# A fixed engine order planned again, with measured durations, tilings and clock activity, and TensorE's first dummy products on the identity

## The diff under test

Tasks and arithmetic are the same. The durations in the plan come from tables by kind of task (`SPANS`, and `MATMULS` with a second number for the activity counted for the clock) instead of a number at each task less a trim; `dense_of` is gone. The plan charges 0.2 us where TensorE goes from one tiling of its array to another, and 0.04 us more for a handover to TensorE. Issue times and landing times of transfers are given other values. The table `LATER` has new values. TensorE no longer waits at its start for `in_cw` and all constants, but for the identity; dummy products use the identity until the first task is done, and the plan may place them from 2.6 us. VectorE prepares its constants ahead of the first task that isn't of `ln1`.

```diff
-TRIM = {"vector": 0.08, "scalar": 0.1, "pool": 0.16}
-SETUP, TOK_LANDS, ROWS_LAND = 9.3, 12.0, 16.0
-HOP, DRAIN, SWITCH = 0.14, 0.06, 1.3
+BEGIN, SETUP, TOK_LANDS, CTX_LANDS, ROWS_LAND = 2.6, 8.7, 12.0, 11.6, 16.1
+HOP, DRAIN, SWITCH = 0.14, 0.2, 1.3
-TURNED = 4.0
+TURNED = 2.4
...
-FILL, WINDOW, ENOUGH, MUST, SLACK, MOST = 0.215, 3.4, 3.6, 3.4, 0.3, 6
+SPANS = {
+    "vector b_shift mh late": 0.33,
...
+MATMULS = {
+    "tensor b_scores_t mh late": (0.95, 0.549), "tensor b_turn_max mh late": (0.217, 0.233),
...
+FILL, FILLED, WINDOW, ENOUGH, MUST, SLACK, MOST = 0.215, 0.176, 3.413, 1.5, 1.12, 0.3, 6
+STEP, SILU, TILING, TO_TENSOR = 0.09, 0.17, 0.2, 0.04
...
-        us = max(us - self.trim.get(engine, 0.0), 0.1) if us and kind not in ("step", "silu") else us
+        name = kind_of(task)
+        self.active[task] = 0.117
+        if kind == "step":
+            us = STEP
+        elif engine == "tensor":
+            us, self.active[task] = MATMULS[name]
+        else:
+            us = SPANS.get(name, us)
...
-            return end[holder[b][1]] + HOP if holder[b][1] in end else None
+            return end[holder[b][1]] + HOP + TO_TENSOR if holder[b][1] in end else None
...
+                    if tiling_of(t) != tiling:
+                        start = max(start, free["tensor"] + TILING)
...
-                    self.work.append((begin, begin + count * FILL, count / 2))
-                self.work.append((start, start + self.us[t], dense_of(t)))
+                    self.work.append((begin, begin + count * FILL, count * FILLED))
+                self.work.append((start, start + self.us[t], self.active[t] + (count * 0.00182 if t[1] == "step" else 0.0)))
...
-ARRIVE = {"a1": 10.0, "a2": 18.0, "ca": 22.0, "mh": 26.0}
+ARRIVE = {"a1": 9.1, "a2": 20.0, "ca": 23.2, "mh": 25.8}
...
-    work = Plan(SETUP)
-    work.trim = TRIM
+    work = Plan(BEGIN)
...
-                eng.matmul(psum[:, bank, 0:P], cw[:, 0:P], cw[:, 0:P], start=True, stop=True)
+                eng.matmul(psum[:, bank, 0:P], operand[:, 0:P], operand[:, 0:P], start=True, stop=True)
...
-                    eng.wait_ge(cw_in, 16)
-                    eng.wait_ge(consts, 2 + 3 * BATCH)
+                    eng.wait_ge(consts, 2)
...
+                    operand = ident
                     for kind, a, n, p in ORDER["tensor"]:
                         if ("tensor", kind, a, n, p) in PLAN.idle:
-                            keep_busy(eng, banks, *PLAN.idle["tensor", kind, a, n, p])
+                            keep_busy(eng, banks, operand, *PLAN.idle["tensor", kind, a, n, p])
                         steps[kind](a, n, p)
+                        if operand is ident:
+                            eng.wait_ge(cw_in, 16)
+                            operand = cw
...
-                        if kind not in ("moments", "normalise") and not prepared:
+                        if a != "ln1" and not prepared:
```

More of the change, by code:

```diff
@@ L107 @@
-FILL, WINDOW, ENOUGH, MUST, SLACK, MOST = 0.215, 3.4, 3.6, 3.4, 0.3, 6
+    "clock lag None": 0.67, "clock load x": -12, "clock rows None": -3.55, "clock weights a1": 4.45,
+    "clock weights a2": 3.75, "clock weights ca": 2.29, "clock weights mh": 7.74, "pool b_bias lnq": -1.07,
+    "pool b_bias lnq late": -1.7, "pool b_bias lnu": 4.09, "pool b_bias lnu late": -0.1, "pool b_rstd ca_n": -1.38,
+    "pool b_rstd ca_n late": 0.91, "pool b_rstd lnq": 0.63, "pool b_rstd lnq late": 0.38, "pool b_rstd lnu": -0.05,
@@ new lines @@
+    "scalar b_hidden swiglu": 1.61, "scalar b_norm ca_n": -0.37, "scalar b_norm ca_n late": 1.66, "scalar b_norm lnq": 0.84,
+    "scalar b_norm lnu": 3.99, "scalar b_norm mlp_n": 2.8, "scalar b_normalise ca_n": 0.09,
+    "scalar b_normalise ca_n late": 0.19, "scalar b_normalise mlp_n": 2.1, "scalar b_queries ca": 0.19,
+    "scalar b_queries ca late": -0.85, "scalar b_queries mh": 1.63, "scalar b_squares ca_n": -0.08,
+    "scalar b_squares ca_n late": -0.59, "scalar compose None": -6.89, "scalar context_keys a2": 3.66,
@@ new lines @@
+    "scalar queries sa": -0.54, "scalar queries3 None": -0.7, "scalar silu None": 0.26, "scalar squares sa_n": 1.52,
+    "scalar values a1": -1.32, "scalar values sa": -1.43, "sync chunk drive": 1.4, "sync chunk geglu": -0.83,
+    "sync chunk late": 0.33, "sync chunk sa": 2.69, "sync load ctx": -2.59, "sync load tok": 0.21, "sync move None": -0.64,
+    "sync store None": -0.02, "sync turn a1": 0.19, "sync turn a2": 0.04, "tensor b_down swiglu": -0.75,
+    "tensor b_drive None": 0.24, "tensor b_drive None late": -0.21, "tensor b_hidden swiglu": -4.98,
@@ new lines @@
+    "tensor b_scores_t ca": -0.37, "tensor b_scores_t ca late": -2.2, "tensor b_scores_t mh": -1.89,
+    "tensor b_scores_t mh late": -11.48, "tensor b_turn_max ca": 0.47, "tensor b_turn_max ca late": -0.95,
+    "tensor b_turn_max mh": 2.25, "tensor b_turn_max mh late": -0.18, "tensor b_weigh ca": 2.1,
+    "tensor b_weigh ca late": 2.07, "tensor b_weigh mh": -1.83, "tensor b_weigh mh late": -0.07, "tensor base None": 6.66,
+    "tensor compose None": 0.9, "tensor context_keys a2": 0.62, "tensor context_keys ca": 3.44,
@@ new lines @@
+    "tensor scores a1": -0.32, "tensor scores sa": 0.01, "tensor scores3 None": -1.87, "tensor scores_t sa": 0.58,
+    "tensor step None": -11.87, "tensor turn3 None": -0.17, "tensor turn_max sa": 0.61, "tensor values a1": 2.02,
+    "tensor values sa": 0.81, "tensor weigh a1": -4.1, "tensor weigh sa": 0.95, "tensor weigh3 None": 6.48,
+    "vector b_hidden swiglu": 0.28, "vector b_hidden swiglu late": 0.94, "vector b_maxima ca": 2.97,
+    "vector b_maxima ca late": 1.86, "vector b_maxima mh": -0.05, "vector b_maxima mh late": -4.62,
@@ new lines @@
+    "vector probs a2": 0.41, "vector queries a1": -7.3, "vector queries a2": -1.77, "vector queries3 None": -0.02,
+    "vector residual a1": 0.69, "vector residual a2": -0.65, "vector residual geglu": -0.61, "vector round a2": -3.46,
+    "vector scale3 None": 1.25, "vector shift sa": 0.63, "vector state None": -0.22, "vector turn3 None": 2.17,
+    "vector values a1": 0.85, "vector values a2": 0.8,
+}
+SPANS = {
+    "vector b_shift mh late": 0.33,
+    "pool b_bias lnq": 0.68, "pool b_bias lnq late": 0.68, "pool b_bias lnu": 0.68, "pool b_bias lnu late": 0.68,
+    "pool b_masked mh": 2.7, "pool b_masked mh late": 2.7, "pool b_rstd ca_n": 0.5, "pool b_rstd ca_n late": 0.49,
+    "pool b_rstd lnq": 0.49, "pool b_rstd lnq late": 0.5, "pool b_rstd lnu": 0.5, "pool b_rstd lnu late": 0.5,
+    "pool b_rstd mlp_n": 0.49, "pool b_rstd mlp_n late": 0.5, "pool bias ln1": 1.21, "pool bias ln2": 1.22,
+    "pool bias ln3": 1.22, "pool bias3 None": 0.68, "pool blank None": 3.82, "pool probs a1": 1.01, "pool probs a2": 1.17,
+    "pool rstd ln1": 0.66, "pool rstd ln2": 0.65, "pool rstd ln3": 0.64, "pool rstd lnc": 0.5, "pool rstd sa_n": 0.65,
+    "pool rstd3 None": 0.5, "pool spread a1": 1.15, "pool spread a2": 0.57, "pool state None": 0.41,
+    "scalar b_drive None": 0.27, "scalar b_exps ca": 0.92, "scalar b_exps ca late": 0.92, "scalar b_exps mh": 0.49,
+    "scalar b_exps mh late": 0.19, "scalar b_hidden swiglu": 0.29, "scalar b_hidden swiglu late": 0.19,
+    "scalar b_norm ca_n": 0.52, "scalar b_norm ca_n late": 0.54, "scalar b_norm lnq": 0.72, "scalar b_norm lnu": 0.72,
+    "scalar b_norm mlp_n": 0.54, "scalar b_normalise ca_n": 0.42, "scalar b_normalise ca_n late": 0.41,
+    "scalar b_normalise mlp_n": 0.42, "scalar b_queries ca": 0.75, "scalar b_queries ca late": 0.75,
+    "scalar b_queries mh": 0.54, "scalar b_squares ca_n": 0.33, "scalar b_squares ca_n late": 0.31,
+    "scalar b_squares mlp_n": 0.33, "scalar compose None": 0.22, "scalar context_keys a2": 0.39,
+    "scalar context_keys ca": 0.74, "scalar context_keys mh": 0.45, "scalar context_values a2": 0.46,
+    "scalar context_values ca": 0.27, "scalar convert a2": 0.72, "scalar exp_table None": 0.11, "scalar exps a1": 2.11,
+    "scalar exps a2": 0.72, "scalar exps sa": 0.93, "scalar exps3 None": 1.74, "scalar hidden geglu": 0.38,
+    "scalar keys a1": 0.69, "scalar keys sa": 1.36, "scalar norm ln1": 0.92, "scalar norm ln2": 0.93,
+    "scalar norm ln3": 0.93, "scalar norm lnc": 0.62, "scalar norm sa_n": 0.75, "scalar normalise sa_n": 0.82,
+    "scalar outputs a1": 0.38, "scalar outputs a2": 0.38, "scalar outputs3 None": 0.29, "scalar queries a1": 0.69,
+    "scalar queries a2": 0.69, "scalar queries sa": 1.17, "scalar queries3 None": 0.19, "scalar silu_table None": 0.11,
+    "scalar squares sa_n": 0.72, "scalar values a1": 0.69, "scalar values ca": 0.41, "scalar values sa": 0.67,
+    "vector b_drive None late": 0.25, "vector b_hidden swiglu": 0.78, "vector b_hidden swiglu late": 0.32,
+    "vector b_maxima ca": 0.77, "vector b_maxima ca late": 0.76, "vector b_maxima mh": 0.38, "vector b_maxima mh late": 0.39,
+    "vector b_moments ca_n": 0.05, "vector b_moments ca_n late": 0.06, "vector b_moments lnq": 0.74,
```

(104 more changed lines are left out.)

106 lines of the change are left out of this document (40 added, 66 removed).

## The computation

```python
# layer 0: self-attention a1 and cross-attention a2, 16 heads, 8-bit fake quantisation of q, k, v and probabilities
x = x + attn(ln1(x), ln1(x));  x = x + attn(ln2(x), context);  x = x + geglu(ln3(x))     # 256 -> 2 x 1024 -> 256
# layer 1: sa (self), ca (cross), 16 heads, RMS norms, no quantisation
x = x + attn(sa_n(x), sa_n(x));  x = x + attn(ca_n(x), ctx);  x = x + swiglu(mlp_n(x))
# layer 2: cross-attention mh, 8 heads, then a recurrence over the 256 tokens
x = x + mha(ln(x), ln(context));  u = (ln(x) @ W_in + b_in) @ Bmat
state[t] = silu(state[t - 1] @ A.T) + u[t]         # width 64, t = 0 .. 255, one after the other
x = x + states @ Cmat + (mean(program_probs) @ W_prog.T + b_prog)
# layer 3: cross-attention on the context, 16 heads, softmax over the queries, then a layer norm
out = layernorm(x + attn3(x, context) @ Wfc + bfc) * gamma + beta
```

## The kernel as it stood

| | before |
|---|---|
| time, median of 3 | 456.68 us |
| the profiled execution, its time | 455.9 us |
| its span, slowest core (core 5) | 454.2 us (cores 444.7 to 454.2) |
| mean granted TensorE clock, 8 cores | 0.966 to 0.985 |
| TensorE busy | 392.0 us (86%) |
| VectorE busy | 259.8 us (57%) |
| ScalarE busy | 206.1 us (45%) |
| GpSimd busy | 80.7 us (18%) |
| share of the chain that ended last | TensorE 64%, VectorE 17%, ScalarE 8%, issue 5% |

### Profiler output for the unedited kernel

One profiled execution on the slowest core, in us unless ns is written; L12 is line 12 of the kernel. 1 busy time (PEld: TensorE's weight loads), 2 busy tenths in 40 slices (PEclk: granted clock), 3 DMA queues, 4 the chain that ended last, 5 costly groups with the idle time before them and its releaser, 6 DMA issues.

```text
span 454.2 us, 16293 instructions; the slowest of 8 cores (444.7 to 454.2 us)
## 1 busy us (share of the span) xinstructions
PE 392.0 (86%) x7120; PEld 278.5 (61%) x7120; DVE 259.8 (57%) x639; ACT 206.1 (45%) x697; POOL 80.7 (18%) x128
## 2 busy tenths in 40 slices
PE   0886867978898999968889999999998999999894
PEld 0664645866786778644678788765675544654442
DVE  1679898894773392293556653377593365210375
ACT  1275856664483414727562422342343343333691
POOL 5334442542242100000100101101200300100001
PEclk9996988988899999999999999999999999999998
DMA  7916444979335200000000000000000000000001
GB/s 181 275 74 116 88 76 102 246 152 208 114 91 151 75 1 1 23 1 2 1 4 4 1 6 3 4 5 3 5 4 4 4 3 4 3 4 4 1 2 47
DMA packets 31574, 23.81 MB, mean 52 GB/s; under 512 B 26486, under 2 KB 28432, under 8 KB 30864
## 3 DMA queue, kind: packets, MB, share of 16 engines
q1 hardware_dynamic: 31360, 21.73, 19.7%
q10 hardware_dynamic: 144, 1.05, 0.9%
HBM read 15.43 MB, written 0.52 MB: 35 GB/s over the span
## 4 chain that ended last, share of the span: by engine, by line
PE 64%; DVE 17%; ACT 8%; issue 5%; DMA 3%; POOL 1%; SPq 1%; DVEq 0%; ACTq 0%; POOLq 0%
PE psum L1508 31%; PE psum L1471 7%; PE psum L1513 5%; PE psum L1313 3%; PE psum L1484 3%; DVE nmax L2000 3%; ACT work L2511 3%; ACT work L2675 2%; PE psum L1322 2%; PE psum L1073 2%; DMA cw<-in_cw 2%; PE psum L1407 2%; DVE nmp L2018 2%; PE psum L1382 1%; DMA turned_late<-w 1%
## 5 line engine op out<-in xcount | busy, mean ns | idle before, releaser
L1508 PE MATMUL psum<-w_l 128*32 128x128 f32 (+3 forms) x2464 | 112.9, 282 | 2.3 <-issue 1.8
L2657 ACT ACTIVATE scanned<-psum 64x2 f32<-64x2 f32 x255 | 42.6, 167 | 91.4 <-PE psum L1508 90.2
L1508 PEld LDWEIGHTS psum<-scanned,a_pad 128*32 128x32 f32 x1032 | 38.5, 108 | 51.4 <-ACT scanned L2657 45.5
L1508 PEld LDWEIGHTS psum<-w_l 128*32 128x32 f32 x2464 | 63.9, 110 | 4.9 <-issue 3.8
L1508 PE MATMUL psum<-scanned,a_pad 128*32 128x2 f32 (+1 forms) x1032 | 59.8, 182 | 1.2 <-issue 0.5
L1073 PE MATMUL psum<-cw 128*128 128x128 f32 x212 | 34.1, 307 | 20.8 <-DMA cw<-in_cw 11.6
L1073 PEld LDWEIGHTS psum<-cw 128*128 128x128 f32 x212 | 28.9, 209 | 26.5 <-DMA cw<-in_cw 11.6
L2511 ACT ACTIVATE work<-psum,nbias,qs 128x256 f32<-128x256 f32 x64 | 35.1, 567 | 5.4 <-DVE w L2092 2.6
L1240 POOL TENSOR_TENSOR brstd<-bms,half 128x1 f32<-128x1 f32 x16 | 8.9, 553 | 160.8 <-DVE bms L2123 103.5
L1471 PE MATMUL psum<-hT,w_l 128*128 128x256 f32 x128 | 30.5, 394 | 0.0
L2000 DVE TENSOR_REDUCE nmax<-psum 128x4 f32<-128x1024 f32 (+1 forms) x24 | 25.7, 1071 | 3.4 <-PE psum L1366 3.4
(11 more groups left out here) (243 smaller groups left out, 702.5 us busy)
## 6 DMA issues: line engine op xcount, KB each, us to landing
w_l<-in_w_l SPq DMA_DIRECT2D x14, 512.0 KB, 6.3
w_l<-in_w_l SPq DMA_DIRECT2D x3, 1024.0 KB, 13.1
w_l<-in_w_l ACTq DMA_DIRECT2D x1, 1024.0 KB, 8.3
w<-in_w_l SPq DMA_DIRECT2D x1, 1024.0 KB, 5.4
rows<-in_rows SPq DMA_DIRECT2D x1, 768.0 KB, 7.1
x_res<-in_x SPq DMA_DIRECT2D x2, 256.0 KB, 8.3
w_l<-x_res SPq DMA_DIRECT2D x4, 128.0 KB, 3.8
out<-work SPq DMA_DIRECT2D x4, 128.0 KB, 1.9
```

Source lines behind the costliest of these rows:

```text
L1508: mm = eng.matmul(out[cut], weights[:, cut], moving, start=start, stop=stop, skip_group_check=True)
L2657: eng.activation(G[0:STATE, :, n + 1], zs[s][0:STATE, n, :], ACT.Silu) \
```

## Expected

The prediction took the start, the layers up to 125 us (VectorE nearly full, TensorE's clock) and the scan's 255 dependent steps to set the time: 456.7 - 2.5 - 3.5 - 3 = 447.7 us, predicted as 448 us, range 438 to 458.

## On the chip

The edit cost 4.9% of the run time.

| | before | after |
|---|---|---|
| time, median of 5 runs | 456.35 us | 477.06 us (474.68 to 494.27) |
| ratio | | 1.0488, 95% interval 1.0419 to 1.0557 |
| profiled execution, its time | 455.9 us | 474.68 us |
| spans of the cores | 444.7 to 454.2 us | 457.7 to 472.9 us |
| mean granted TensorE clock | 0.966 to 0.985 | 0.899 to 0.963 |

The kernel is 20.7 us slower.

The account below looks back on a forecast made before the run.

Parts of the forecast that it names:

- The warm-up starts earlier and frees the first transposes: Kernel start: warm-up moves onto the identity, so the first transposes can begin near 11.8 us; about -2.5 us.
- Measured clock activity gives back a third of what 1.2 GHz costs: Layers up to 125 us: planning by measured activity gives back a third of 11 us clock cost, -3.5 us.
- Tasks placed better between the scan's steps: Scan: measured durations place tasks between steps better, giving back a quarter of 11.7 us, -3 us.
- The way to the other side: Layers up to 125 us, tail or start: six to eight misplaced 1 us waits make 463 us; slower 0.16.

## Looking back

### Why the prediction was wrong

The forecast was 448 us, faster; the kernel takes 477.06 us, 20.7 us more than before.

**The main cause is TensorE's granted clock, for about 12 of the 20.7 us: in every execution of the changed kernel at least one pair of cores has a mean clock near 0.90 or below, in the profiled one from a level of 0.81 that lasts about 160 us (from 19.5 to 179 us), and the slowest core is always one of those.** In the profiled execution that pair ends at 472.4 and 472.9 us and the others at 457.7 to 468.3 us, and the scan starts on it about 11 us later than on the others (303.5 and 302.4 us against a mean of 291.6). Whether the level comes depends on how TensorE's first work is placed, and runs in both orders show it. With the new order, the long warm-up and all planned gaps filled, the kernel took 460.38 us with all clocks above 0.96; without the 5 dummy products that close a gap of 1.27 us ahead of the first dense projection it took 480.20 us with all eight cores near 0.91. With the old order and the long warm-up it took 465.57 us with the gap open and 451.95 us with it closed. Each of these two comparisons goes across two chips, but each chip had one kernel with the gap open and one with it closed, and the level came with the open gap on both. The long warm-up isn't the only way to the level: the new order with the short warm-up took 478.62 us, with pairs near 0.90 again, and with the first gap alone closed three executions of four still had it.

A ladder of medians and of one undisturbed execution shows the sizes. Its steps come from different chips, on two of which the kernel before differed by 1.7 us, and the undisturbed execution is one of four, so they are sizes and no exact parts:

| from | to | us | what goes |
|---|---|---|---|
| the change, 477.06 | one execution of it with the first gap closed and no core at 0.81, 465.09 | 12.0 | 0.81 |
| 465.09 | all planned gaps filled, 460.38 | 4.7 | time at 0.50 ahead of the scan, a mean of 33.3 to 11.9 us |
| 460.38 | the old order with long warm-up and first gap closed, 451.95 | 8.4 | the new order and its dummies |
| before, 456.35 | 451.95 | -4.4 | what the early warm-up with the first gap closed gives |

12.0 + 4.7 + 8.4 - 4.4 = 20.7 us.

The steps of the prediction, one by one:

- **The warm-up starts earlier and frees the first transposes, -2.5 us.** The mechanism was right and the size near: on core 5 they began at 12.48 instead of 14.34 us. What the prediction didn't have is the price, a term that it put at nothing: with the long warm-up alone the old order took 465.57 us, 2.4% more than the kernel before. TensorE was at full clock from about 5 to 8 us instead of 13 to 20 us, so on all cores the gap of 1.27 us ahead of the first projection now stood ahead of a dense run at full clock. That this is what draws the level isn't shown, and it can't be the whole condition: in the trace of before, cores 2, 3, 6 and 7 had full clock from 13.4 to 14.2 us, the same gap and a first projection from 14.9 to 15.6 us, and no 0.81. With the gap closed, in the old order, the new start makes the kernel 0.85% faster than before (ratio 0.9915, interval 0.9876 to 0.9954).
- **Measured clock activity gives back a third of what 1.2 GHz costs, -3.5 us.** This is the step that failed, and with the wrong sign. It expected a better clock because the plan's numbers for it were measured ones, and it counted with the levels of 2.4 and 1.2 GHz alone; the runs showed a third, 0.81, which cost about 12 us. On the six cores without 0.81 the time at 0.50 ahead of the scan rose from a mean of 20.1 to 34.1 us. The new plan has 155 dummy products instead of 106, but 36 of them are the warm-up (6 before). The other 119 stand at 25 places, where the plan before had 100 at 28, and left cores 1 and 6 with 47.8 and 44.4 us at 1.2 GHz. Filling the planned gaps brought it to 11.9 us, and that is worth about 4.7 us: the prediction's idea, bought by filling gaps and not by the new thresholds.
- **Tasks placed better between the scan's steps, -3 us.** Right in sign and mis-sized: the scan takes a mean of 136.8 instead of 137.6 us, 0.8 us. It also starts later, partly because some tasks of the attention mh and of the MLP, 3.0 us more of TensorE by the plan's own table, now stand ahead of it.
- **The way to the other side, 463 us by misplaced waits and tail work.** It is there, and its size was near once the clock is set aside: with all planned gaps filled and no 0.81 the new order took 460.38 us. Its chance was taken as small. The part behind the scan grew from a mean of 30.3 to 34.0 us: the score tasks stand together, TensorE waits 2.41 us for exponentials, and then runs 10 us and more at 0.50. In layer 0 the new order does gain: on core 5 the last scores of a2 start at 108.3 instead of 123.3 us. But the first scores of layer 1's self-attention start at 167.9 instead of 156.1 us, and the lead melts from there: the last of them start at 190.5 instead of 198.6 us, the last scores of its cross-attention at 240.3 instead of 240.9 us, and the scan itself at 287.7 instead of 285.6 us. So part of the lead in layer 0 was made by putting layer 1 off. How the 8.4 us of the order divide further wasn't tested.

The plan's own simulation, built into the kernel, sees none of this. It knows one clock, and gives the new order 430.0 us (the kernel before gave itself 455.8 us). The best core of the profiled execution needs 457.7 us, and the best of all five executions 452.2 us. A search for priorities in such a model pays nothing for a task at 1.2 GHz or at 0.81.

### What to carry to other kernels

Where an all-core kernel begins with TensorE work, look at the granted clock of every core just behind the first dense run, and for levels other than 1.00 and 0.50; five dummy products in a gap of 1.27 us there were worth 13.6 us in one order and 19.8 us in the other, each measured across two chips that differ by 1.7 us. A plan that is searched against its own model should be charged for the clock it will get, and each new order be judged by clocks of all cores over several executions, since one pair of cores can set the time. When a schedule and a start are changed together, run the start alone in the old schedule first: here it was a loss by itself (1.024) and a gain with one line more (0.9915).

### What the runs showed of the hardware

- The granted clock of 0.81 comes and goes by pairs of neighbouring cores (2 and 3; 6 and 7), with both cores of a pair within 0.3 us of each other (each counted from its own first instruction), and also on all eight. The Trainium skill, page "TensorE: Matmul & The Clock Gate", Part 1, has the limiter take a whole die; here two cores of a die had it in the profiled execution of the change and the other two had none.
- It sets in at 17.8 to 20.2 us, and is gone 159.3 to 160.2 us later, on all 20 cores of the four profiles that have it, with some short stretches at 0.50 in between. The Trainium skill, in Part 1 of the same page, says that it holds while the load lasts; here it ended under full load (28.00 of 28.00 us busy up to 178 us, then 1.00 with 21.22 of 21.80 us busy).
- More work kept it away: with 5 dummy products on the weights of `in_cw` between the transposes and the first dense projection, no core had a mean clock below 0.96 in 10 executions, when the plan's gaps were filled or the order was the old one. In the new order without the other gaps filled they weren't enough, and three of four executions had a pair near 0.90 or below. That a step from idle to dense work sets it off fits part of these runs, but what the limiter measures wasn't tested.
- The kernel before is probably not free of it: in five of nine executions on the second chip and two of seven on the first one pair of cores had a mean clock near 0.92, the mean that cores with 160 us at 0.81 have in the same order (0.913 to 0.925), and the time was 5 to 9 us longer. None of these executions was profiled.
